# Moving the type biases of two relational graph layers from TensorE to VectorE, and the coefficients from VectorE to ScalarE

## The diff under test

The bias products and what prepared them go. The biases stand in a tile of 128 partitions (bt), loaded once per layer. VectorE takes ps_y out by an addition of bt into a new tile yt; ScalarE multiplies yt by the coefficients into y (`weighted`), one activation per tile, five per strip. The products of each group now start and end their own sum in ps_y. VectorE's order changes: the pieces of tiles 0 to 2 come in `second`, and those of tiles 3 and 4 behind `out`.

```diff
--- before.py
+++ after.py
@@ -2344,7 +2344,7 @@
     NS = sh.NS
     iota, ident, pre, precoef = res["iota"], res["ident"], res["pre"], res["precoef"]
     idx, rw = res["idx"], res["rw"]
-    NSET = 5
+    NSET = 3
 
     sems = []
     with ExitStack() as ctx:
@@ -2363,13 +2363,8 @@
 
         wall = t("wall", [D, KK, D])
         wself = t("wself", [D, D])
-        b4 = t("b4", [PER, TILES, D])
-        b4p = t("b4p", [PER, 3, TILES, D], BF16)
-        b4r = t("b4r", [PER, TILES, D])
-        b12 = t("b12", [3 * PER, TILES, D], BF16)
-        q4 = t("q4", [PER, P])
-        q4b = t("q4b", [PER, P], BF16)
-        q12 = t("q12", [3 * PER, P], BF16)
+        bt = t("bt", [P, TILES, D])
+        yt = t("yt", [P, 2, TILES, D])
         bs = t("bs", [1, D])
         bsr = t("bsr", [1, D])
         bsp = t("bsp", [1, 3, D], BF16)
@@ -2408,7 +2403,7 @@
         ps_o = ps("ps_o", [P, 512])
 
         w_in, moved, consts, split, gate = sem("w_in"), sem("moved"), sem("consts"), sem("split"), sem("gate")
-        q4_step, passed = sem("q4_step"), sem("passed")
+        passed, ya_raw, yb_raw = sem("passed"), sem("ya_raw"), sem("yb_raw")
         own_in, c9_in, ysp_in, res_in, st_out = (
             sems_of(n_, QUAD) for n_ in ("own_in", "c9_in", "ysp_in", "res_in", "st_out"))
         landed = res["landed"][name]
@@ -2444,9 +2439,10 @@
                 sp.wait_ge(consts, NSET)
                 sp.dma_start(wself[:, :], weights[KK, :, :]).then_inc(w_in, 16)
                 for c, d_, t_ in ((0, 1, 0), (1, 1, 4), (3, 0, 0), (4, 0, 4)):
-                    sp.dma_start(b4[:, c, :], bias[d_ * R + t_:d_ * R + t_ + PER, :]).then_inc(w_in, 16)
-                sp.dma_start(b4[0:1, 2, :], bias[2 * R - 1:2 * R, :]).then_inc(w_in, 16)
-                sp.dma_start(b4[1:2, 2, :], bias[R - 1:R, :]).then_inc(w_in, 16)
+                    rows = bias[d_ * R + t_:d_ * R + t_ + PER, :]
+                    sp.dma_start(bt[:, c, :], rows.unsqueeze(1).to_broadcast([PER, CAP, D])).then_inc(w_in, 16)
+                for q, k in ((0, 2 * R - 1), (1, R - 1)):
+                    sp.dma_start(bt[q * CAP:(q + 1) * CAP, 2, :], bias[k:k + 1, :].to_broadcast([CAP, D])).then_inc(w_in, 16)
                 sp.dma_start(bs[:, :], bias[KK:KK + 1, :]).then_inc(w_in, 16)
                 for j in range(QUAD):
                     move_rows(sp, sh, own, xin[:, j, :], j, False, own_in[j])
@@ -2455,8 +2451,6 @@
                         load_res(j, j)
                 sp.wait_ge(split, 1)
                 for k in range(3):
-                    sp.dma_start(b12[k * PER:(k + 1) * PER, :, :], b4p[:, k, :, :]).then_inc(moved, 16)
-                    sp.dma_start(q12[k * PER:(k + 1) * PER, :], q4b[:, :]).then_inc(moved, 16)
                     sp.dma_start(b9[3 * k:3 * k + 3, :], bsp[0:1, :, :]).then_inc(moved, 16)
                 sp.wait_ge(pre_out, 16 * TILES)
                 for j in range(QUAD):
@@ -2491,14 +2485,6 @@
             @block.gpsimd
             def _(pool):
                 G = nc.gpsimd
-                G.memset(q4[:, :], 1.0).then_inc(q4_step, 1)
-                pool.wait_ge(q4_step, 1)
-                G.affine_select(out=q4[:, :], in_=q4[:, :], compare_op=ALU.is_ge, fill=0.0, base=0,
-                                pattern=[[1, P]], channel_multiplier=-CAP).then_inc(q4_step, 1)
-                pool.wait_ge(q4_step, 2)
-                G.affine_select(out=q4[:, :], in_=q4[:, :], compare_op=ALU.is_ge, fill=0.0, base=CAP - 1,
-                                pattern=[[-1, P]], channel_multiplier=CAP).then_inc(consts, 1)
-
                 def gather(to_, at, done):
                     G.indirect_dma_start(to_, None, gathered[0:sh.N, :], bass.IndirectOffsetOnAxis(ap=at, axis=0)) \
                         .then_inc(done, 16)
@@ -2535,7 +2521,6 @@
                 V.tensor_copy(iota16[:, :], iota[:, 0:NSLOT]).then_inc(consts, 1)
                 V.memset(xin[:, :, :], 0.0).then_inc(consts, 1)
                 V.memset(xres[:, :, :], 0.0).then_inc(consts, 1)
-                V.memset(b4[:, :, :], 0.0).then_inc(consts, 1)
                 v.sem_inc(o_free, 1)
                 v.wait_ge(consts, NSET)
                 v.wait_ge(w_in, 16 * 12)
@@ -2546,28 +2531,26 @@
                     ins.then_inc(chain, 1)
                     v.wait_ge(chain, n[0])
 
-                V.tensor_copy(q4b[:, :], q4[:, :])
-                for a, r, o in ((b4, b4r, b4p), (bs, bsr, bsp)):
-                    sl = (slice(None), slice(None), slice(None)) if a is b4 else (slice(None), slice(None))
-                    pk = lambda k: o[:, k, :, :] if a is b4 else o[:, k, :]
-                    link(V.tensor_copy(pk(0), a[sl]))
-                    link(V.tensor_tensor(r[sl], a[sl], pk(0), ALU.subtract))
-                    link(V.tensor_copy(pk(1), r[sl]))
-                    link(V.tensor_tensor(pk(2), r[sl], pk(1), ALU.subtract))
+                link(V.tensor_copy(bsp[:, 0, :], bs[:, :]))
+                link(V.tensor_tensor(bsr[:, :], bs[:, :], bsp[:, 0, :], ALU.subtract))
+                link(V.tensor_copy(bsp[:, 1, :], bsr[:, :]))
+                link(V.tensor_tensor(bsp[:, 2, :], bsr[:, :], bsp[:, 1, :], ALU.subtract))
                 v.sem_inc(split, 1)
-                def products(part, out, w):
+                def with_bias(part, out):
 
                     if part == 0:
-                        V.tensor_tensor(out[:, 0:2, :], ps_y[:, 0, 0:2 * P].rearrange("p (c d) -> p c d", c=2),
-                                        w[:, 0:2].unsqueeze(2).to_broadcast([P, 2, D]), ALU.mult)
-                        return V.tensor_scalar(out[0:SPARE, 2, :], ps_y[0:SPARE, 0, 2 * P:3 * P], w[0:SPARE, 2:3], None, ALU.mult)
-                    return V.tensor_tensor(out[:, 3:5, :], ps_y[:, 1, 0:2 * P].rearrange("p (c d) -> p c d", c=2),
-                                           w[:, 3:5].unsqueeze(2).to_broadcast([P, 2, D]), ALU.mult)
+                        V.tensor_tensor(out[:, 0:2, :], ps_y[:, 0, 0:2 * P].rearrange("p (c d) -> p c d", c=2), bt[:, 0:2, :], ALU.add)
+                        return V.tensor_tensor(out[0:SPARE, 2, :], ps_y[0:SPARE, 0, 2 * P:3 * P], bt[0:SPARE, 2, :], ALU.add)
+                    return V.tensor_tensor(out[:, 3:5, :], ps_y[:, 1, 0:2 * P].rearrange("p (c d) -> p c d", c=2), bt[:, 3:5, :], ALU.add)
 
                 v.wait_ge(ya_ps, 1)
-                products(0, ysp, precoef[:, :]).then_inc(pre_y, 1)
+                link(with_bias(0, ysp))
+                V.tensor_tensor(ysp[:, 0:2, :], ysp[:, 0:2, :], precoef[:, 0:2].unsqueeze(2).to_broadcast([P, 2, D]), ALU.mult)
+                V.tensor_scalar(ysp[0:SPARE, 2, :], ysp[0:SPARE, 2, :], precoef[0:SPARE, 2:3], None, ALU.mult).then_inc(pre_y, 1)
                 v.wait_ge(yb_ps, 1)
-                products(1, ysp, precoef[:, :]).then_inc(pre_y, 1)
+                link(with_bias(1, ysp))
+                V.tensor_tensor(ysp[:, 3:5, :], ysp[:, 3:5, :], precoef[:, 3:5].unsqueeze(2).to_broadcast([P, 2, D]), ALU.mult) \
+                    .then_inc(pre_y, 1)
 
                 def selections(j, q, tiles):
                     for c in tiles:
@@ -2581,21 +2564,20 @@
                     v.wait_ge(rest_of, j + 1)
                     V.tensor_tensor(y2[:, h, tiles, :], yr[:, h, tiles, :], upper(yr[:, h, tiles, :]), ALU.subtract).then_inc(done, 1)
 
-                def first(j, q, quad):
+                def first(j, q):
 
                     if not isinstance(j, int) or j >= 2:
                         v.wait_ge(closed, j - 1)
                     selections(j, q, FIRST)
                     v.wait_ge(ya_ps, j + 2)
-                    products(0, y[:, q, :, :], at_of(rw, j)[:, TILES:2 * TILES]).then_inc(ya_up, 1)
+                    with_bias(0, yt[:, q % 2, :, :]).then_inc(ya_raw, 1)
+
+                def second(j, q, quad):
+                    selections(j, q, SECOND)
                     v.wait_ge(ysp_in[q], quad * 16 + 16)
                     pieces(j, q, slice(0, 3), ya_up, ya_rest, ya_sb)
-
-                def second(j, q):
-                    selections(j, q, SECOND)
                     v.wait_ge(yb_ps, j + 2)
-                    products(1, y[:, q, :, :], at_of(rw, j)[:, TILES:2 * TILES]).then_inc(yb_up, 1)
-                    pieces(j, q, slice(3, 5), yb_up, yb_rest, yb_sb)
+                    with_bias(1, yt[:, q % 2, :, :]).then_inc(yb_raw, 1)
 
                 def out(j, q, quad):
                     v.wait_ge(o_ps, j + 1)
@@ -2632,18 +2614,19 @@
                     V.scalar_tensor_tensor(shift[:, h, :], mv[:, h, :, 0], -1.0, rs2[:, h, :], ALU.mult, ALU.mult) \
                         .then_inc(shift_sb, 1)
 
-                first(0, 0, 0)
+                first(0, 0)
 
                 def step(j, q, quad):
-                    second(j, q)
+                    second(j, q, quad)
                     whole = not isinstance(j, int)
                     if last and (whole or j >= 2):
                         norm(j - 2, (q - 2) % QUAD)
```

(35 more changed lines are left out.)

## What the kernel has to compute

```python
output = embeddings
for l in range(N_LAYERS):              # 2 layers
    W, b = rgcn_weights[l], rgcn_biases[l]
    agg = segment_sum(output[srcs], seg, num_segments=2 * R * n)
    agg = agg.reshape(2 * R, n, -1)
    hidden = output @ W[-1] + b[-1]
    for r in range(R):                 # 9 types
        for inv in (0, 1):
            s = r + R * inv
            msum = agg[s] @ W[s] + count[s] * b[s]
            hidden = 2.0 * (hidden + msum) / cnt[s]
    if l + 1 < N_LAYERS:
        hidden = relu(hidden)
    output = hidden
```

## The kernel as it stood

| | |
|---|---|
| time, median of 3 | 3693.25 us (3691.64 to 3695.65) |
| profiled execution | 3696.61 us, span 3694.9 us |
| TensorE granted clock, mean | 0.913 |
| busy: TensorE / its weight loads | 85% / 53% |
| busy: VectorE / ScalarE / GpSimd | 72% / 42% / 58% |
| TensorE busy in 1400 to 1450 us | 50.00 us, clock 1.00 |

### Its profile

The page is one execution under the profiler, slowest core; times in us unless marked ns, Lnnn a source line. Parts: engine busy times, 40 slices in busy tenths (PEclk is TensorE's granted clock), DMA queues, the critical chain, the costliest instruction groups (busy, mean ns, idle before and its releaser), DMA issues. The chain is left out here.

```text
span 3694.9 us, 92573 instructions
## 1 busy us (share of the span) xinstructions
PE 3155.0 (85%) x28876; PEld 1971.8 (53%) x28903; DVE 2648.7 (72%) x8237; ACT 1560.7 (42%) x4166; POOL 2158.3 (58%) x2211
## 2 busy tenths in 40 slices
PE   4564859749999999996999999999969998677777
PEld 3553648625555555554555555555545555344444
DVE  3536989936666666665788888888845554788888
ACT  2231014313333333332455555555533333566666
POOL 0077710057767666663776666666557776555554
PEclk9555965569999999998999999999989999899999
DMA  0000010033333333333444444444446665566665
GB/s 15 1 2 2 2 61 2 2 83 108 106 105 105 103 103 103 103 104 88 110 136 132 134 131 130 131 131 133 118 119 178 176 177 161 164 188 189 187 187 165
DMA packets 306612, 404.24 MB, mean 109 GB/s; under 512 B 81675, under 2 KB 274447, under 8 KB 306351
## 3 DMA queue, kind: packets, MB, share of 16 engines
q1 hardware_dynamic: 236495, 280.69, 23.8%
q0 software_dynamic: 69984, 121.88, 15.3%
HBM read 291.24 MB, written 110.96 MB: 109 GB/s over the span
## 5 line engine op out<-in xcount | busy, mean ns | idle before, releaser
L2503 POOL DMA_INDIRECT r_xg<-in_x,n_idx x655 | 635.2, 970 | 267.3 <-issue 238.1
L2503 POOL DMA_INDIRECT r_xg<-dram_h,n_idx x655 | 633.7, 967 | 269.4 <-issue 238.9
L2788 PE MATMUL r_ps_h<-r_sel,r_y 128*128 128x384 bf16 x2620 | 725.2, 327 | 0.1
L2970 POOL DMA_INDIRECT k_xg<-dram_hs,n_gi x328 | 313.4, 955 | 235.0 <-PE k_ps_h L3181 109.8
L2788 PE MATMUL r_ps_h<-r_sel,r_yr 128*128 128x384 bf16 x1310 | 427.7, 327 | 0.0
L3176 PE MATMUL k_ps_h<-k_sel,k_xg 128*128 128x384 bf16 (+1 forms) x786 | 259.4, 330 | 177.7 <-DVE k_x L3033 107.2
L2970 POOL DMA_INDIRECT k_xg<-dram_x,n_gi x328 | 319.1, 973 | 149.2 <-issue 95.7
L2574 DVE TENSOR_SCALAR r_sel<-r_iota,n_rw 128x384 bf16<-128x384 f16 x1310 | 356.2, 321 | 32.9 <-DVE r_outb L2605 31.2
L1553 POOL DMA_INDIRECT dram_slots<-b_recs,b_rowi x196 | 220.6, 1126 | 245.7 <-DVEq L1677 183.6
L2788 PEld LDWEIGHTS r_ps_h<-r_sel,r_y 128*128 128x128 bf16 x2620 | 256.5, 98 | 184.3 <-DVE r_y L2582 29.0
L2668 ACT ACTIVATE r_tb<-r_ps_t 128x256 f32<-128x256 f32 x264 | 101.3, 384 | 567.2 <-PE r_ps_t L2754 566.9
(11 more groups left out here) (398 smaller groups left out, 6793.0 us busy)
## 6 DMA issues: line engine op xcount, KB each, us to landing
dram_h<-r_outb SPq DMA_DIRECT2D x131, 192.0 KB, 2.0
r_xin<-dram_h SPq DMA_DIRECT2D x131, 192.0 KB
dram_x<-r_outb SPq DMA_DIRECT2D x131, 192.0 KB, 2.0
k_xin<-dram_x SPq DMA_DIRECT2D x131, 192.0 KB
dram_hs<-k_outb SPq DMA_DIRECT2D x131, 192.0 KB
k_xin<-dram_hs SPq DMA_DIRECT2D x131, 192.0 KB, 2.8
k_xres<-dram_x SPq DMA_DIRECT2D x131, 192.0 KB, 2.5
r_xin<-in_x SPq DMA_DIRECT2D x130, 192.0 KB, 2.6
```

The lines of the kernel that those rows point to most:

```text
L2503: G.indirect_dma_start(to_, None, gathered[0:sh.N, :], bass.IndirectOffsetOnAxis(ap=at, axis=0)) \
L2788: ins = M.matmul(acc, piece, sel[:, h, c, :], start=False, stop=c == last_tile and k == 2)
L2970: G.indirect_dma_start(xg[:, i % 2, c, :], None, gathered[0:sh.N, :], bass.IndirectOffsetOnAxis(ap=gi[:, i, c:c + 1], axis=0)).then_inc(do ...
```

## Expected

TensorE paced the first layer, with a nearly closed loop through the engines that the change lengthens. First layer 85 us plus second layer 183 us gave 268 us more: 3960 us, range 3840 to 4065.

## On the chip

Run time went up by 6.3%.

The changed kernel took 3927.4 us (median of 4, 3923.6 to 3929.6) against 3693.6 us before in the same comparison: 1.0632 times as long, 95% interval 1.0614 to 1.065, that is 234 us more. Its profiled execution took 3925.9 us, with a span of 3924.2 us and a mean granted TensorE clock of 0.915 (before 0.913).

What follows compares the result with a forecast made beforehand.

Steps and rivals of the forecast that it cites:

- a closed loop through all engines: Relational strips: hidden-row transposes, VectorE's reads, selections, pieces, scatter products, next transposes; nearly closed before, VectorE waiting 30.5 us over 75 strips.
- TensorE sets the pace of the first layer before: First relational layer, 131 strips: TensorE runs without a gap, so it sets the strip time before the change.
- The saving: TensorE, each relational strip: removing the bias products saves 0.39 us, from 0.27 for the pair and 0.12 for the third.
- The pair ahead of the transposes: Two bias products before the transposes into r_ps_o: said to occupy 0.27 us per strip, 1101.52 to 1101.79.
- The third product: The remaining bias product of each relational strip on TensorE, put at 0.12 us.
- What the change puts into the loop: Each strip: ScalarE's three activations, about 1.1 us with hand-overs, and pieces of tiles 3 and 4, about 0.87; together about 1.95.
- r_ps_o comes earlier: Each strip: without the pair of bias products r_ps_o comes 0.27 us earlier, cutting the loop's 1.95 us to 1.7.
- The first layer's loss: First relational layer: 0.5 us left after slack plus 0.15 for the self-weight product's wait; 0.65 x 131 = 85 us.
- the forecast 0.5 us: First layer, per strip: what is left of the 1.7 us loop growth after 1.17 us slack before the last piece's product.
- The second layer's loss: Second relational layer: TensorE already waits for the last piece, so 1.4 of the 1.7 us counts; 1.4 x 131 = 183 us.
- The discount for stalls that were not there: Second layer: 1.4 us taken of 1.7, since strips of 7.6 us (600 us for 79) were said to hold overlapping stalls.
- The other side: Relational layers: if VectorE's queue had slack everywhere, only 0.39 x 262 = 102 us saving shows, 3591 us; faster given 0.07.

## Afterwards

### Why the prediction was right

- Forecast was a loss of 267 us (3960 us) from a closed loop through all engines, from the read of r_ps_o back to the next read; 3927.4 us was measured, 234 us more than before. The main cause of the loss is the place of two VectorE instructions, the pieces of tiles 3 and 4: behind the output of the strip before instead of ahead of it. With them alone moved back the changed kernel took 3693.6 us, which is 0.9995 times the time before (0.9985 to 1.0004). In the changed kernel they stretch each strip by 0.92 us in both layers: the selections behind them start about 0.7 us later, and the first three selections take about 0.2 us longer.
- The rest of the change comes out even, by chance. Without ScalarE's multiplication (the coefficients left out of the result) and with VectorE's old order the kernel took 3550.7 us: the bias products that are gone are worth about 144 us. Putting the multiplication on ScalarE takes 143 us back (3693.6 against 3550.7 us), and 146 us under the new order (3927.4 against 3781.2 us).
- The step that says that TensorE sets the pace of the first layer before was right, and it held for the second layer too: TensorE was busy for 400.00 us of 400 in both, and without the bias products strips fell from 7.03 to 6.49 us.
- The saving was mis-sized: 0.39 us a strip was counted, 0.54 us measured. The pair ahead of the transposes costs 0.36 us, not 0.27: the time that TensorE loses ahead of the pair was left out by counting from the first product's start. The third product, put at 0.12 us, cost 0.12 us; 0.06 us more lie in the transposes.
- What the change puts into the loop was sized well: 1.95 us were counted, and from the read of r_ps_o to the end of the last piece of tiles 0 to 2 it took 1.97 us more in the first layer (3.45 to 5.42 us, medians) and 2.00 us more in the second (4.30 to 6.30 us). But r_ps_o comes earlier by 0.41 us, not 0.27: from the scatter of tiles 0 to 2 to the next read it took 2.42 us before and 2.00 us in the changed kernel.
- The first layer's loss, forecast at 0.65 us a strip, was 0.49 (7.03 to 7.52 us). Of the forecast 0.5 us were what the loop grew by beyond its slack (before, that last piece was ready 1.17 us ahead of its scatter product), and 0.15 us were added for the self-weight product, which waits for r_xt. The wait is there (0.42 us), but it adds nothing: the scatter behind it needs VectorE's last piece too, which came last, 0.06 us ahead of the scatter in both layers. Without the other wait the scatter would start 0.75 us after the self-weight product; it started 0.89 us after it.
- The second layer's loss, forecast at 1.4 us, was 1.33 (7.03 to 8.36 us), and there luck had a part. The forecast took 1.7 us with no slack, as TensorE was said to wait for the last piece already; the row read there is one of weight loads, which waited 16.4 us, while the products themselves waited 0.0 us. The piece was in truth ready 0.26 us ahead of its product. Then 0.3 us were taken off for other stalls, since a strip was said to take 7.6 us, from 79 strips in 600 us; that stretch held the change from one layer to the next, and a strip in full swing took 7.03 us. The discount for stalls that were not there stood in for a slack that was.
- The prediction saw one loop, in which ScalarE's 1.1 us and the pieces' 0.87 us add up. In the changed kernel that loop is closed, as doubling ScalarE's three activations shows: strips grew by 0.92 and 0.88 us, as much as the added activations (0.90 us); the kernel grew by 330 us, the rest with a granted clock that fell from 1.00 to 0.95. But there is a shorter one that it did not see: r_ps_o, output and statistics, pieces of tiles 3 and 4, their scatter products, and TensorE's work up to the next r_ps_o. It closes without ScalarE's multiplication: with that taken away and the new order kept the kernel still took 3781.2 us, where the one loop had promised about 3680, and TensorE waited 1.13 us a strip in the second layer for those pieces. In the changed kernel the longer loop hides it (8.36 against 7.79 us a strip in the second layer), which is why overlooking it did not spoil the forecast.
- Nor is ScalarE's price its 1.1 us in every strip. With the old order it cost 0.11 us a strip in the first layer (6.49 to 6.60 us) and 0.94 us in the second (6.50 to 7.44 us). Without the multiplication the last piece was ready 1.07 us ahead of its product in the first layer, and that slack hid it; in the second, where the statistics had used it up, only 0.14 us were left.
- The other side, 3591 us if VectorE had slack everywhere, did not come about. 3550.7 us shows that it was even too high for the saving alone.

Neither engine that had to be waited for was saturated (VectorE 67% busy, ScalarE 50%). The Trainium skill, "Perfetto Trace Analysis", section "Optimizing Scalar/DVE Operations", describes such engines, which are not full but cause gaps on others, and advises to break instructions up so that work is done sooner. The trace agrees with the diagnosis: 366.28 us of 400 for TensorE. Breaking up was not run here; the order of two whole instructions was enough to win 234 us.

Not run: r_xt, the operand of the self-weight product, turned out ahead of the multiplication on ScalarE. With the pieces of tiles 3 and 4 moved back TensorE waits 0.71 us for r_xt in the second layer, but the wait that ends last there is the one for VectorE's pieces of tiles 0 to 2, 0.06 us ahead of the scatter. Moving r_xt ahead would take that wait away and put the 0.47 us of its own activation ahead of the multiplication, and so ahead of the pieces; by these rows no gain is to be expected, and a loss is possible.

### What to carry to other kernels

Where an engine's queue serves two strips in turn, write down the loop from an output read back to itself, and look for every loop through the moved instruction, the short one included; the longest sets the strip. An instruction that is free ahead of a wait, in time in which its engine would stand idle, can cost its length behind it: two instructions of 0.88 us together cost 0.92 us a strip here, 234 us in all. It can also cost less or more: without ScalarE's multiplication the new order cost 0.39 us a strip in the first layer, where TensorE's own work of 6.49 us fills most of the new loop of 6.88 us, and 1.29 us in the second, where the statistics stand in that loop too. When two waits end close to each other, look which ends last: taking away the other gains nothing. Take the time of a strip from the distance of like instructions in full swing, not from a stretch divided by a count, which may hold a change of layers.

### What the runs showed of the hardware

The selections, one VectorE instruction of the same shape in all kernels, took 320 ns on average between 1000 and 1600 us of the kernel before, 326 without ScalarE's multiplication in VectorE's old order, 311 with the pieces of tiles 3 and 4 alone moved back, 346 under the new order without ScalarE's multiplication, and 371 in the changed kernel; three of them took 0.78 us at 1103.69 in the kernel with these pieces moved back, and 0.97 us at 1101.14 in the changed one. So their time depends on where they stand in the schedule. In that stretch of the changed kernel the 160 selections during which a gather of GpSimd came to its end took 467 ns on average (up to 525), and the 122 with no gather beside them 299. A gather alongside is not enough: in the second layer (2050 to 2450 us) the 162 selections that lay wholly inside a gather's span took 307 ns. The Trainium skill, "SBUF — State Buffer", section "SBUF: two separate sides", says that VectorE, in some of its instructions, and GpSimd share one pair of ports under an exclusive lock, and that the loser waits until the other is done. The long selections around a gather's end could be such waits, while the 307 ns inside a gather show no lock over the whole of its span. No run here took the gathers away, so the cause stays open.
